# A quantised decoder layer: four tiles in turn in the first attention rounds, scale rows spread by DMA, and compares on GpSimd

### Which function is being tuned?

```python
x = layernorm(x + attn(x)); x = layernorm(x + xattn(x, ctx)); x = layernorm(x + ffn(x))

# attn: 32 query heads, 8 key/value heads of 128; the 4-bit weights come as int32
w = (qw - 8) * repeat(scales, 128, axis=0)          # for q, k, v and o
q, k, v = x @ wq, x @ wk, x @ wv; q, k = rope(q), rope(k)
out = (softmax(causal(q @ k.T / sqrt(128))) @ v) @ wo

# ffn: 512 -> 2048 -> 512, ternary weights
thr = mean(abs(w)) * 0.7
wq  = sign(w) * (abs(w) > thr)
out = (silu(x @ gate.T * gate_scale) * (x @ up.T * up_scale)) @ down.T * down_scale
```

### Which lines change?

- The first 32 steps take four tiles in turn, group by group, in place of 16 steps with two. Four output banks are held; the two banks that had served to spread scales are two of them. Score and transpose scratch stays in the halves of the weighed banks until step 43.
- The scale rows, once scaled by their factors, are stored to DRAM (`sc_dram`). Each piece's row is then read back, broadcast over 128 partitions, into one of six ring slots, and VectorE multiplies in place. The 84 products on TensorE go. There are now 88 pieces (group 0's output columns are made in the attention block too), three to a step after the first ones.
- The prologue broadcasts raw scale rows for group 0 directly from the input, for the 768 projection columns only; the factor is applied while ScalarE and VectorE split high and low parts. The split of the scale rows into three bfloat16 parts goes. The peak of x is taken from the eight column tiles.
- The context and feed-forward weight sums start at step 28, in place of step 16.
- In the feed-forward block GpSimd does the compares of chunks 4 to 47, with four buffers in place of two; VectorE keeps the selects.

```diff
+            sp.dma_start(sc[:], ins["scales"]).then_inc(sc_in, 16)
+            for t, home in ((0, stage[:, 0, :]), (1, stage[:, 1, :]), (2, keep["c_raw"][:]), (3, keep["x_raw"][:])):
+                sp.dma_start(home, ins["x_t"][t]).then_inc(x_in, 16)
+            for t, home in ((4, keep["xt32"][:]), (5, keep["x1_out"][:]), (6, stage[:, 2, :]), (7, stage[:, 3, :])):
+                sp.dma_start(home, ins["x_t"][t]).then_inc(x_in2, 16)
+            for k in range(KT):
+                sp.dma_start(landing(GROUPS - 1, k)[:, 0:PC], w_int[0, k][:, 0:PC]).then_inc(w_in[k], 16)
+                sp.dma_start(w32[:, k, :], ins["scales"][k:k + 1, 0:PC].to_broadcast([P, PC])).then_inc(w_in[k], 16)
+            for k in range(KT):
+                sp.dma_start(landing(GROUPS - 1, k)[:, PC:WC], w_int[0, k][:, PC:WC]).then_inc(keep["group_in"][0], 16)
+            for k in range(KT):
...
+            def scale(k):
+                dve.wait_ge(w_in[k], 32)
+                nc.vector.scalar_tensor_tensor(out=w32[:, k, :], in0=landing(GROUPS - 1, k)[:, 0:PC], scalar=-8.0,
+                                               in1=w32[:, k, :], op0=ALU.add, op1=ALU.mult).then_inc(first_scaled, 1)
 
...
-            third = part_rows[2]
-            chain(nc.vector.tensor_tensor(sc[third, :], sc[third, :], parts[third, :], ALU.subtract))
-            nc.vector.tensor_copy(parts[third, :], sc[third, :]).then_inc(sc_ready, 1)
-            chain(nc.vector.tensor_tensor(fac[:, 10:11], fac[:, 0:1], fac[:, 1:2], ALU.mult))
-            chain(nc.vector.tensor_scalar(fac[:, 10:11], fac[:, 10:11], float(HD) ** -0.5, None, ALU.mult))
-            chain(nc.vector.tensor_tensor(fac[:, 11:12], fac[:, 2:3], fac[:, 3:4], ALU.mult))
-            dve.wait_ge(small_in, 80)
-            chain(nc.vector.tensor_scalar(keep["g8"][:], keep["g8"][:], float(XD) ** 0.5, None, ALU.mult))
-            dve.wait_ge(sc_ready, 1)
+                last = peak_of(k, sc[:, a:b])
+            chain(last)
...
+            def high(k):
+                act.wait_ge(first_scaled, k + 1)
+                for part, (a, b) in enumerate(blocks[:3]):
+                    last = nc.scalar.activation(weights[:, 0, k, 0, a:b], w32[:, k, a:b], ACT.Copy,
+                                                scale=fac[:, 5 + part:6 + part])
+                last.then_inc(first_hi, 1)
+
+            act.wait_ge(sc_factors, 1)
...
         @block.gpsimd
         def _(pool):
-            for k in range(POOL_K):
-                pool.wait_ge(hi_done, k + 1)
-                nc.gpsimd.tensor_tensor(weights[:, 0, k, 1, :], w32[:, k, :], weights[:, 0, k, 0, :],
-                                        ALU.subtract).then_inc(lo_pool, 1)
-            pool.wait_ge(lo_pool, POOL_K)
...
-    CUTS = ((0, 512), (512, 1024), (1024, WC))
-    UNIT0 = KT
-    PIECES = (GROUPS * KT - UNIT0) * len(CUTS)
-    RING = 5
-    HELD = 3
-    PER_STEP = 2 * len(CUTS)
-
-    CHUNK_FROM, CHUNK_TO = FIRST, STEPS - 6
...
     CHUNKS = TILES + SUMS
-    PEAKS_AT = FIRST + 8
+    PEAKS_AT = SWITCH + 2
 
...
+        return n % ROUND if n < FIRST else n // GROUPS
 
     def group_of(n):
-        return n // 2 if n < FIRST else n % GROUPS
+        return n // ROUND if n < FIRST else n % GROUPS
+
+    def made_by(n):
+
+        return 0 if n < -1 else min(PIECES, 7 if n < 0 else 11 + 3 * n)
 
     def pieces_of(n):
 
-        return [j for j in range((n + 1) * PER_STEP, (n + 2) * PER_STEP) if j < PIECES]
+        return list(range(made_by(n - 1), made_by(n)))
+
+    def group_made(g):
+
+        return KT + g * KT * CUTN
 
     def piece(j):
-        unit, cut = UNIT0 + j // len(CUTS), j % len(CUTS)
+        if j < KT:
+            return 0, j, CUTN - 1, CUTS[CUTN - 1]
+        unit, cut = KT + (j - KT) // CUTN, (j - KT) % CUTN
         return unit // KT, unit % KT, cut, CUTS[cut]
 
...
+        def o_ps(t):
+            return oacc[:, t if t < ROUND else t % 2, :]
...
+                g, k, cut, (a, b) = piece(j)
+                reached(sp, lo_done, j - RING + 1)
+                unit = g * KT + k
+                sp.dma_start(ring[j % RING][:, 0:b - a], sc_dram[unit:unit + 1, a:b].to_broadcast([P, b - a])
+                             ).then_inc(slot_in[j % RING], 16)
+                if 0 < g < GROUPS - 1 and cut == 0:
+                    if g + 1 == GROUPS - 1:
+                        sp.wait_ge(scaled, KT)
+                    sp.dma_start(weights[:, g + 1, k].rearrange("p r c -> p (r c)").bitcast(I32), w_int[g + 1, k]
+                                 ).then_inc(keep["group_in"][g + 1], 16)
+                if j == PIECES // 2:
+                    sp.wait_ge(xt_split, 2)
+                    for half in range(2):
+                        part = slice(half * XD, (half + 1) * XD)
+                        sp.dma_start(wqk[0][part, :], ins["wq_t"]).then_inc(wqk_in, 16)
+                        sp.dma_start(wqk[1][part, :], ins["wk_t"]).then_inc(wqk_in, 16)
+            sp.wait_ge(lo_done, PIECES)
...
-            def spread_piece(j):
-                g, k, cut, (a, b) = piece(j)
-                reached(pe, scaled, j - 1)
-                part, at = (parts[0], a) if cut < 2 else (parts[1], 0)
-                nc.tensor.matmul(scale_ps[j % 2][:, 0:b - a],
-                                 pick[:, g * KT + k:g * KT + k + 1].to_broadcast([P, P]),
-                                 part[:, at:at + b - a], start=True, stop=True).then_inc(spread, 1)
...
             def make(j):
                 g, k, cut, (a, b) = piece(j)
                 dve.wait_ge(keep["group_in"][g], 16 * KT)
-                dve.wait_ge(spread, j + 1)
-                reached(dve, lo_done, j - RING + 1)
-                integers = weights[:, g, k].rearrange("p r c -> p (r c)").bitcast(I32)
-                nc.vector.scalar_tensor_tensor(out=ring[j % RING][:, 0:b - a], in0=integers[:, a:b], scalar=-8.0,
-                                               in1=scale_ps[j % 2][:, 0:b - a], op0=ALU.add, op1=ALU.mult
-                                               ).then_inc(scaled, 1)
+                dve.wait_ge(slot_in[j % RING], 16 * (j // RING + 1))
+                integers = weights[:, g if g else GROUPS - 1, k].rearrange("p r c -> p (r c)").bitcast(I32)
+                made = ring[j % RING][:, 0:b - a]
+                nc.vector.scalar_tensor_tensor(out=made, in0=integers[:, a:b], scalar=-8.0, in1=made, op0=ALU.add,
+                                               op1=ALU.mult).then_inc(scaled, 1)
...
+def compare(nc, eng, on, keep, q):
+
+    matrix = q % 2 if q < FIRST_DOWN else 2
+    eng.wait_ge(keep["raw_in"][q % RAW], 16 * (q // RAW + 1))
+    reached(eng, keep["raw_used"], q - BELOW + 1)
+    on.tensor_scalar(keep["below"][:, q % BELOW, :], keep["raw"][:, q % RAW, :],
+                     keep["thr"][:, 3 + matrix:4 + matrix], None, ALU.is_lt).then_inc(keep["below_done"], 1)
+
+
+def quantise(nc, dve, keep, q):
+
+    matrix, j = (q % 2, q // 2) if q < FIRST_DOWN else (2, q - FIRST_DOWN)
+    dve.wait_ge(keep["below_done"], q + 1)
+    nc.vector.scalar_tensor_tensor(out=keep["ternary"][:, matrix, j, :], in0=keep["raw"][:, q % RAW, :],
+                                   scalar=keep["thr"][:, matrix:matrix + 1], in1=keep["below"][:, q % BELOW, :],
+                                   op0=ALU.is_gt, op1=ALU.subtract).then_inc(keep["raw_used"], 1)
 
...
@@ -1451,6 +1462,8 @@
 
         @block.gpsimd
         def _(pool):
+            for q in range(EARLY, CHUNKS):
+                compare(nc, pool, nc.gpsimd, keep, q)
             for n in range(TILES):
```

More of the change, by code:

```diff
@@ L70, in prepare_block @@
         sem = lambda name: ctx.enter_context(nc.semaphore(name))
[L71 to L78, removed]
+        w32 = sb("w32", [P, KT, PC], F32)
+        sc = sb("sc", [UNITS, WC], F32)
+        stage = sb("stage", [P, 4, KT * P], F32)
+        peak = sb("peak", [P, 10], F32)
+        mx = sb("mx", [4, 1], F32)
+        diag = sb("diag", [4, 4], F32)
         turn_ps = ctx.enter_context(nc.psum_tensor("turn_ps", [P, 512], F32))
@@ L108, in _, with across @@
+            for k in range(KT):
+                sp.dma_start(landing(GROUPS - 1, k)[:, PC:WC], w_int[0, k][:, PC:WC]).then_inc(keep["group_in"][0], 16)
+            for k in range(KT):
+                sp.dma_start(landing(1, k), w_int[1, k]).then_inc(keep["group_in"][1], 16)
         @block.tensor
         def _(pe):
-            def across(values, count):
-                a, b = values.start, values.stop
+            def across(values, rows, count):
+                n = values.stop - values.start
@@ L139, in chain, with widest @@
                 dve.wait_ge(step_done, done[0])
-            def across(values, count):
+            def widest(values, rows, count):
                 n = values.stop - values.start
                 dve.wait_ge(turned, count)
-                chain(nc.vector.tensor_reduce(mx[0:n, :], turn_ps[0:n, 0:P], AX.X, ALU.max))
```

(156 more changed lines are left out.)

184 lines of the change are left out of this document (71 added, 113 removed).

### Where does the old version spend its time?

The page is one execution under the profiler, slowest core; times in us unless marked ns, Lnnn a source line. Parts: engine busy times, 40 slices in busy tenths (PEclk is TensorE's granted clock), DMA queues, the critical chain, the costliest instruction groups (busy, mean ns, idle before and its releaser), DMA issues. The chain is left out here.

```text
span 1055.8 us, 24334 instructions
## 1 busy us (share of the span) xinstructions
PE 953.1 (90%) x9134; PEld 624.1 (59%) x9134; DVE 800.0 (76%) x1487; ACT 495.2 (47%) x1332; POOL 371.3 (35%) x355
## 2 busy tenths in 40 slices
PE   1479999999999999999999599998899959899997
PEld 0366666777777777777776255555555535344443
DVE  6678888688887877778777288889888867877644
ACT  1456565334334334434334278778877723333200
POOL 0578887223222222223222144455545430000000
PEclk9989999999999999999999789999999989999999
DMA  9680000021121121202100130111011003322011
GB/s 356 261 327 2 2 2 22 32 67 55 54 98 42 42 91 42 82 22 81 42 12 31 41 115 31 42 35 31 13 40 40 16 11 122 120 98 60 1 40 40
DMA packets 32292, 70.27 MB, mean 67 GB/s; under 512 B 4448, under 2 KB 6880, under 8 KB 32064
## 3 DMA queue, kind: packets, MB, share of 16 engines
q1 hardware_dynamic: 30704, 67.89, 18.9%
q10 hardware_dynamic: 1488, 1.02, 0.4%
HBM read 64.70 MB, written 4.19 MB: 65 GB/s over the span
## 5 line engine op out<-in xcount | busy, mean ns | idle before, releaser
L443 PE MATMUL pj<-keep_xt_hi,keep_weights 128*128 128x128 f16 x2560 | 235.3, 221 | 5.5 <-DVE by_sin L620 3.2
L443 PE MATMUL pj<-keep_xt_lo,keep_weights 128*128 128x128 f16 x1280 | 225.5, 221 | 0.0
L443 PEld LDWEIGHTS pj<-keep_xt_hi,keep_weights 128*128 128x128 f16 x2560 | 198.4, 99 | 30.8 <-issue 20.4
L772 POOL TENSOR_TENSOR rot<-by_cos,by_sin 128x640 f32<-128x640 f32 x64 | 98.6, 1541 | 214.8 <-DVE by_sin L620 214.8
L727 ACT ACTIVATE probs<-probs,neg_max 128x64 f32<-128x64 f32 x256 | 85.8, 336 | 187.8 <-DVE neg_max L635 187.8
L517 PE MATMUL oacc<-keep_weights,c_hi 128*128 128x512 f16 x512 | 153.4, 381 | 2.5 <-DVE c_lo L652 2.5
L443 PEld LDWEIGHTS pj<-keep_xt_lo,keep_weights 128*128 128x128 f16 x1280 | 126.5, 99 | 0.0
L620 DVE TENSOR_TENSOR by_sin<-pj,keep_sin 64x640 f32<-64x640 f32 x128 | 105.2, 822 | 1.7
L1260 POOL TENSOR_TENSOR p_q<-p_q,q_rcp 128x512 f32<-128x512 f32 x64 | 66.7, 1042 | 99.1 <-DVE q_rcp L1098 97.3
L517 PE MATMUL oacc<-keep_weights,c_lo 128*128 128x512 f16 x256 | 97.5, 381 | 0.0
L517 PEld LDWEIGHTS oacc<-keep_weights,c_hi 128*128 128x128 f16 x512 | 46.7, 98 | 50.2 <-DVE c_lo L652 3.1
(11 more groups left out here) (221 smaller groups left out, 2356.2 us busy)
## 6 DMA issues: line engine op xcount, KB each, us to landing
keep_weights<-in_w_int SPq DMA_DIRECT2D x32, 640.0 KB, 16.7
ffn_in<-in_ffn_w SPq DMA_DIRECT2D x48, 256.0 KB, 3.1
keep_raw<-in_ffn_w SPq DMA_DIRECT2D x48, 256.0 KB, 2.7
keep_weights<-in_x_rows SPq DMA_DIRECT2D x1, 2048.0 KB, 11.1
x_res<-in_x_rows SPq DMA_DIRECT2D x8, 256.0 KB, 2.7
ffn_in<-in_c_rows SPq DMA_DIRECT2D x8, 256.0 KB, 3.6
x_scratch<-keep_x_out SPq DMA_DIRECT2D x8, 256.0 KB, 2.0
keep_x_raw<-x_scratch SPq DMA_DIRECT2D x8, 256.0 KB, 3.5
```

Source lines behind the costliest of these rows:

```text
L443: last = nc.tensor.matmul(pj[:, at:at + HD], w[:, g, k, at:at + HD], xs[:, k * P:(k + 1) * P], start=(k == 0 and part == 0), stop=(k == KT ...
L772: nc.gpsimd.tensor_tensor(rot[:].rearrange("p (b h q) -> p h b q", b=2, h=GH + 1), by_cos[:].rearrange("p (h b q) -> p h b q", h=GH + 1, b=2),
```

### How long did it take before?

| what | before |
|---|---|
| median of three runs | 1057.34 us (1057.26 to 1059.84) |
| profiled execution, its own time | 1057.58 us |
| span of the profile | 1055.8 us |
| TensorE busy (share of the span) | 953.1 us (90%) |
| VectorE busy | 800.0 us (76%) |
| ScalarE busy | 495.2 us (47%) |
| GpSimd busy | 371.3 us (35%) |
| mean granted TensorE clock | 0.978 |

### Faster or slower?

Change in run time: +4.1%.

The kernel became slower: 1101.89 us median (1100.21 to 1103.3), beside 1057.97 us for the kernel before in the same runs. The ratio is 1.041, with a 95% interval of 1.0392 to 1.0428. The span of the profiled execution is 1100.1 us.

What follows compares the result with a forecast made beforehand. The prediction took TensorE to set attention's pace once weights are in place. It summed 22 us from early steps, 10 from the prologue and 2 from the feed-forward to 34 us, so 1023 us, range 1010 to 1040.

Steps and rivals of the forecast that it cites:

- The early steps should run at 8.0 to 8.2 us, 22 us gained.: Attention steps that make pieces: without spreading products and with three pieces a step, not six, 8.0 to 8.2 us; 22 us.
- The same term, second half: Early attention steps: TensorE sets the pace, the moved work hides behind 8 us steps on DMA; counted as 22 us.
- an excess of 25 us: First 15 attention intervals: 9.63 us each against 7.98, about 25 us over, said to hold 84 spreading products plus waits for pieces.
- The prologue gives 10 us.: Prologue: without the scale split and with 768 columns for 1,280, attention begins near 27 us; 10 us of 11 gained.
- 2 us in the feed-forward.: Feed-forward: VectorE loses 19.9 us of compares, but TensorE had waited only 4.8 us for ternary weights; 2 us gained.
- The 1.06 us that the prediction gave for a subtraction of 128x512: Feed-forward: GpSimd's subtraction time, used as the yardstick for its compare of 128x512 with a per-partition threshold.
- A slower kernel: Feed-forward gate and up stage: GpSimd compares over 5 us hold it to 140 us or more, ending near 1066; slower: 0.05.
- Broadcasts arriving late in the ring: Ring slots for scale rows: late broadcasts could bring smaller losses; no size given.
- The score and transpose scratch kept in the shared banks up to step 43: Attention, 12 further steps up to the switch: stalls on shared scratch banks without spreading products between; smaller loss, no size given.

### Why the prediction missed the slowdown

Forecast was 1023 us (1010 to 1040), faster; measured was 1101.89 us. The main cause is the order of work on GpSimd. Of each block of weights the first 512 columns are one piece, and its low part (the subtraction that GpSimd does) overwrites integers that VectorE needs for the block's two later pieces, so it waits for both of their products on VectorE. In steps 1 to 26 this low part stands on GpSimd ahead of the next step's rotation of q and k, and VectorE makes the second of the two products late in that step. The rotation starts 4.5 us after its last input in these steps (4.8 in two of them), and the step takes 10.78 us. With that low part moved behind the softmax scaling, a step later, and nothing else changed, the kernel took 1055.4 us and the steps 9.00 us: 46.5 us are the order's, more than the whole loss of 44. With pieces cut so that the low part waits for one later product instead of two, the rotation was held 2.83 us, the steps took 9.21 us and the kernel 1062.9 us. So the first 1.7 us taken off the wait shortened the step by 1.57 us, and the remaining 2.8 us by only 0.21, because VectorE's work sets the step from there on.

- **"The early steps should run at 8.0 to 8.2 us, 22 us gained."** This is the step that failed. It took TensorE to set the pace once its spreading products were gone, and counted engine time only, not what each engine's queue holds in front of the rotation. The early steps took 10.78 us, held by the low part ahead of the rotation on GpSimd, and the 27 steps after the first copy of v took 51.0 us more in place of 22 less.
- **The same term, second half.** Even with the order mended the steps take 9.0 us, not 8.1, and the kernel only about equals the one before (1055.4 beside 1057.8): its 27 steps took 244.2 us, 3.8 more than before, where 22 less had been forecast. VectorE is then the full engine, 92% busy. Its product read the scales from PSUM before and never took more than 0.69 us in the attention steps, also under a rotation on GpSimd; with the row in SBUF it takes 0.675 us when it starts ahead of GpSimd's instruction and up to 1.51 us when it starts behind. The operand's place alone, put into the kernel before, cost 16 us (1073.6 us) for 84 products; and with the order mended and the product made with one tensor operand in place of two, the kernel took 1039.4 us and the steps 8.47. The change traded 29 us of TensorE work (21.0 us in 56 products and 8.1 us in 28) for VectorE time, which the prediction had not priced. It had also taken these products and some waits to lie within an excess of 25 us, which they alone exceed.
- The Trainium skill, page "SBUF — State Buffer", section "Who interferes with whom", says that a VectorE instruction with two SBUF inputs contends with a GpSimd instruction that reads SBUF, and one with a single SBUF input outside the two-port modes does not. The traces agree: 0.69 us at most with the scales in PSUM, up to 1.51 us with both in SBUF. The same section says that a `tensor_scalar` in a two-port mode contends as well; the one-operand product agrees, at 0.41 us for 512 columns started ahead of GpSimd's instruction and 0.88 us for 256 started behind it.
- **"The prologue gives 10 us."** The attention block did begin 10.6 us sooner (27.8 beside 38.4 us), but the first copy of v only 6.8 us sooner. Seven pieces stand before it: VectorE waited 3.0 us for their first broadcasts, and their products then took up to 1.67 us each beside GpSimd. The mechanism was right, the size was not.
- **"2 us in the feed-forward."** The direction was right and the size too small: the compares alone on GpSimd, in the kernel before, took 5.8 us off. TensorE's 4.8 us of waiting for ternary weights went down to nothing. The compare takes 1.78 us on GpSimd, but it hides under 6.1 us of products. The 1.06 us that the prediction gave for a subtraction of 128x512 is a mean over two widths; those of 512 columns took 1.16 us in the kernel before.
- **A slower kernel** was given a chance of 0.05, for a GpSimd compare over 5 us that would end near 1066 us. The kernel is slower, but not for that reason: the compare takes 1.78 us, and the part from the last copy of v to the end took 6.3 us less.
- **Broadcasts arriving late in the ring** were named as a smaller loss. Beside the 3.0 us at the start, VectorE's products had 0.3 us of idle time before them from 100 to 290 us, so the DMA did keep up there.
- **Open:** the last 36 steps take 6.4 us more (8.16 us each, beside 7.98), also with the order mended. The score and transpose scratch kept in the shared banks up to step 43, named in the prediction as a smaller loss, and the denser weight sums both lie there; no run parted them. Of the 6.4 us 4.1 fall in the first 16 of these steps, up to step 43, and most steps there take 8.13 us, as against 7.93 from step 49 on, while the sums still run; this points to the scratch and does not show it.

TensorE's clock also fell in the slow steps, but cost next to nothing there. From 100 to 280 us its mean granted clock was 0.95, in five stretches at the lower level of 1.2 GHz, while TensorE was busy 147 of 180 us; it was 1.00 with the order mended and TensorE busy 163 us. The products did stretch (those into the output banks took 400 ns on average over the kernel after and 381 before), but TensorE had idle time to take it up: four of the five steps with such a stretch took 10.78 us to within 0.01, the fifth 11.13. Of two steps in a row of the kernel after, the one at a clock of 0.84 was no longer than the one at 1.00 (length, then busy time of PE, PEld, DVE, ACT and POOL, granted clock, DMA share, GB/s):

```profile
169.93:180.71 10.78, 8.41 (x103) 5.99 (x102) 7.30 (x11) 4.67 (x17) 6.00 (x6) 1.00 0.39 125
180.71:191.49 10.78, 9.80 (x102) 6.55 (x102) 6.99 (x11) 4.67 (x17) 6.00 (x6) 0.84 0.42 121
```

### What carries over to other kernels?

Before moving a side job to a new cut or pace, write down for each in-order engine what stands ahead of the critical instruction and for which later instruction it waits; a wait that reaches into the next step can set the step, as it did here (10.78 us, and 9.00 without it). Here work taken off the full engine was worth only what the next engine had free, so price the replacement's operands too: the same VectorE instruction of 512 columns went from 0.68 to 1.51 us when its second operand moved from PSUM to SBUF beside a busy GpSimd.

### What did the runs show of the hardware?

A VectorE product with two SBUF operands took from 0.675 us up to 1.51 us for 512 columns, and from 0.42 to 1.01 us for 256 in the steady steps, by nothing but its position against GpSimd's work: the short time when it started first or alone, the long one when GpSimd's instruction had started before it. The delay repeats to within about 10 ns from step to step. GpSimd pays as well where VectorE started first: its subtraction of 512 columns took 1.16 us in some positions and 1.74 in others, and its softmax scaling 0.61 or 0.98 us. With the second operand in PSUM the 512-column product kept its 0.68 us under a running GpSimd rotation. A compare of 128x512 with a per-partition threshold took 1.78 us on GpSimd and 0.48 on VectorE.
